# Embeddings kept in DRAM by field, with one store a unit from the queue of the loads

**Trace summary.** The page is one execution under the profiler, slowest core; times in us unless marked ns, Lnnn a source line. Parts: engine busy times, 40 slices in busy tenths (PEclk is TensorE's granted clock), DMA queues, the critical chain, the costliest instruction groups (busy, mean ns, idle before and its releaser), DMA issues.

```text
span 208.1 us, 4516 instructions
## 1 busy us (share of the span) xinstructions
PE 179.2 (86%) x1790; PEld 121.4 (58%) x1790; DVE 146.1 (70%) x107; ACT 79.8 (38%) x277; POOL 101.4 (49%) x100
## 2 busy tenths in 40 slices
PE   0094939966989598999999999999999998899995
PEld 0082838763646374657676676766667675556541
DVE  1004680894979895979999999998999979610213
ACT  3000333463271526263617545364454545620310
POOL 3777777787878787887878777500000000000000
PEclk9999696999999999999999999999999999999999
DMA  4375767658589494968869699599679300000000
GB/s 109 79 171 133 229 166 179 157 146 213 166 224 257 94 256 88 274 141 220 232 134 274 143 245 242 122 251 260 143 196 283 102 3 0 0 3 0 0 0 0
DMA packets 30630, 30.88 MB, mean 148 GB/s; under 512 B 16817, under 2 KB 24113, under 8 KB 30610
## 3 DMA queue, kind: packets, MB, share of 16 engines
q1 hardware_dynamic: 14674, 28.25, 49.5%
q10 hardware_dynamic: 12864, 1.55, 5.5%
q0 software_dynamic: 3072, 0.79, 4.0%
HBM read 29.01 MB, written 1.57 MB: 147 GB/s over the span
## 4 chain that ended last, share of the span: by engine, by line
PE 42%; POOL 24%; DMA 15%; issue 8%; DVE 4%; ACT 3%; SPq 2%; ACTq 2%; DVEq 0%
POOL emb L205 24%; PE x_ps L327 19%; DMA x_rows<-emb 8%; DMA ax<-x_rows 4%; PE ps L361 4%; PE x_ps L303 4%; PE x_ps L431 3%; DVE z L233 3%; PE ring L315 3%; PE x_ps L414 3%; PE ring L368 2%; ACT bd L491 2%; DMA emb<-table,idx_sb 2%; PE ring L425 2%; PE ps L347 1%
## 5 line engine op out<-in xcount | busy, mean ns | idle before, releaser
L233 DVE TENSOR_TENSOR z<-ring,ax 128x2048 f32<-128x2048 f32 (+1 forms) x54 | 108.2, 2046 | 19.6 <-PE ring L315 19.6
L205 POOL DMA_INDIRECT emb<-table,idx_sb x96 | 101.2, 1054 | 31.7 <-issue 29.0
L327 PE MATMUL x_ps<-z,w_sb 128*64 128x256 f32 (+1 forms) x864 | 96.6, 368 | 14.1 <-ACT x_sb L446 10.3
L327 PEld LDWEIGHTS x_ps<-z,w_sb 128*64 128x64 f32 x864 | 60.9, 142 | 40.6 <-ACT x_sb L446 15.3
L219 DVE TENSOR_TENSOR z<-ax,rx 128x1536 f32<-128x1536 f32 (+1 forms) x18 | 28.5, 1582 | 15.8 <-DMA rx<-x_rows 11.8
L491 ACT ACTIVATE bd<-ps,mask_sb 128x96 f32<-128x96 f32 (+1 forms) x144 | 35.4, 438 | 0.3 <-PE ps L338 0.2
L446 ACT ACTIVATE x_sb<-x_ps 128x256 f32<-128x256 f32 (+1 forms) x36 | 13.3, 369 | 54.0 <-PE x_ps L303 36.7
L303 PE MATMUL x_ps<-z,w_sb 128*64 128x256 f32 (+1 forms) x216 | 24.3, 361 | 0.4 <-DVE z L219 0.4
L315 PE MATMUL ring<-x_sb,sel_sb 32*128 32x256 f32 (+1 forms) x288 | 18.9, 377 | 1.7 <-ACT x_sb L446 0.9
L303 PEld LDWEIGHTS x_ps<-z,w_sb 128*64 128x64 f32 x216 | 15.3, 141 | 6.8 <-DVE z L219 1.0
L446 ACT ACTIVATE g_sb<-ps 128x416 f32<-128x416 f32 (+1 forms) x18 | 8.6, 479 | 26.1 <-PE ps L361 24.9
(11 more groups left out here) (31 smaller groups left out, 44.1 us busy)
## 6 DMA issues: line engine op xcount, KB each, us to landing
ax<-x_rows SPq DMA_DIRECT2D x23, 384.0 KB
rx<-x_rows SPq DMA_DIRECT2D x23, 384.0 KB
rx<-x_rows SPq DMA_DIRECT2D x18, 192.0 KB
ax<-x_rows SPq DMA_DIRECT2D x18, 192.0 KB
emb<-table,idx_sb POOLq DMA_INDIRECT x96, 2.5
w_sb<-w SPq DMA_DIRECT2D x2, 384.0 KB, 5.0
x_rows<-emb ACTq DMA_DIRECT2D x14, 48.0 KB, 3.6
x0c<-x_rows SPq DMA_DIRECT2D x14, 48.0 KB
```

The lines of the kernel that those rows point to most:

```text
L205: nc.gpsimd.indirect_dma_start(out=emb[:, g, :], out_offset=None, in_=table[:, :], in_offset=bass.IndirectOffsetOnAxis(ap=idx_sb[:, g:g + ...
L233: nc.vector.tensor_tensor(z2[:, u % 2, i, 0:J * n * D].rearrange("p (j s n) -> p j s n", j=J, s=2), right[:, :, :, 0:n // 2 * D], left, AL ...
L327: mm = nc.tensor.matmul(x2_ps[s * H:(s + 1) * H, 0:ns], w1_sb[:, i, j], z2[:, u % 2, i, at], start=(i == 0 and j == 0), stop=(i == I - 1 a ...
```

**Old kernel.**

| what | before |
|---|---|
| median time of 3 runs (lowest, highest) | 211.18 us (210.45, 211.61) |
| the profiled execution's own time | 209.91 us |
| its span | 208.1 us |
| TensorE busy | 179.2 us, 86% |
| VectorE busy | 146.1 us, 70% |
| GpSimd busy | 101.4 us, 49% |
| ScalarE busy | 79.8 us, 38% |
| mean granted clock of TensorE | 0.984 |

**Task.**

```python
def _cin_forward(X0, Ws):          # X0: (512, 24, 16)
    Xk = X0
    outs = []
    for W in Ws:                   # three layers of 64
        H_prev = Xk.shape[1]
        Wr = W.reshape(F_, H_prev, W.shape[1])
        Xk = jnp.einsum('bfd,bhd,fho->bod', X0, Xk, Wr)
        outs.append(Xk.sum(axis=2))
    return jnp.concatenate(outs, axis=1)
...
e = jnp.stack([tbl_0[ids[:, 0]], ..., tbl_23[ids[:, 23]]], axis=1)
z = _cin_forward(e, (W0, W1, W2))
h = jnp.concatenate([z, dense_ctx], axis=1)
h = jnp.maximum(h @ W_top1 + b_top1, 0.0)
h = jnp.maximum(h @ W_top2 + b_top2, 0.0)
y = h @ W_top3
```

**Modification.** The scratch holds X0 field by field. The gathers' index table is permuted to suit, and one transfer a unit stores it all. ScalarE issues the stores of units 0 to 3, SyncE those from unit 4 on, each in front of that unit's loads. A unit is loaded with four transfers for `rx`, three for `ax`, and one for `x0i`, which comes in the order that TensorE turns, so that ScalarE's sort goes. On TensorE the outer sums of unit u-2 and the turn of X0 of unit u come ahead of the products of unit u. Layer 1 runs two units ahead from unit 5 on. The constants and the core of the diff:

```diff
-SWITCH = 7
+SWITCH = 5
-START_STORES = {0: 3, 1: 4, 6: 9, 7: 10, 8: 11}
-MID_STORES = {4: 7, 5: 8, 8: 12, 9: 13, 10: 14, 11: 15, 12: 16, 13: 17}
-END_STORES = {2: 5, 3: 6}
-PIECES = [1] + [2] * 3 + [4] * 3 + [2] * 11
-AXB, RXB, XCB = 4, 3, 6
+AXB, RXB, X0B = 4, 3, 4
...
-            if 0 in parts:
-                eng.dma_start(dst[0], src).then_inc(stored[u], 16)
-            if 1 in parts:
-                eng.dma_start(dst[1][:, :, 0:2 * D], src[:, :, D:3 * D]).then_inc(stored_again[u], 16)
-                eng.dma_start(dst[1][:, :, 2 * D:3 * D], src[:, :, 0:D]).then_inc(stored_again[u], 16)
+            src = emb[:, first:first + I * nb].rearrange("p (i b) d -> p i (b d)", i=I)
+            dst = x0_rows[u][0:F * n * D].rearrange("(i p x) -> p i x", i=I, x=nb * D)
+            eng.dma_start(dst, src).then_inc(stored[u], 16)
...
+                def by_v(i, first, end):
+                    row = 8 * i + first if 8 * i + first < F else 0
+                    src = rows[row:row + end - first].rearrange("v (a n) -> v a n", a=1)
+                    sp.dma_start(rx[first * U:end * U, u % RXB, i * m:(i + 1) * m],
+                                 src.to_broadcast([end - first, U, m])).then_inc(rx_in[u % RXB], 16)
+                def by_u(i):
+                    src = rows[i * U:(i + 1) * U].rearrange("(a u) n -> a u n", a=1)
+                    sp.dma_start(ax[:, u % AXB, i * m:(i + 1) * m],
+                                 src.to_broadcast([V, U, m])).then_inc(ax_in[u % AXB], 16)
+                if u > FIRST_STORES:
+                    store(sp, u)
+                sp.wait_ge(stored[u], 16)
+                if u >= RXB:
+                    sp.wait_ge(z1_done, u - RXB + 1)
+                by_v(0, 0, V)
+                by_v(1, 0, V)
+                by_v(2, 0, U)
+                by_v(2, U, V)
+                if u >= AXB:
+                    sp.wait_ge(z2_done, products(u - AXB, I - 1))
+                for i in range(I):
+                    by_u(i)
+                if u >= X0B:
+                    sp.wait_ge(x0_turned, u - X0B + 1)
+                k = F * SIZES[u] // GB
+                sp.dma_start(x0i[0:k, u % X0B], rows.rearrange("f (q n) -> (f q) n", n=GB * D))\
+                    .then_inc(x0i_in[u % X0B], 16)
...
+                if u >= 2:
+                    outer_sums(u - 2)
+                x0_by_column(u)
                 if SWITCH < u < LAST:
                     main1(u + 1)
                 main2(u, 0)
-                if u >= 2:
-                    outer_sums(u - 2, u)
...
                 if SWITCH < u < LAST:
                     x1_copy(u + 1)
-                x0_sort(u)
-                if u >= 2:
-                    g_copy(u - 2)
-                if u in MID_STORES:
-                    store(act, MID_STORES[u])
+                bd_build(u)
+                if u >= 1:
+                    x2t_copy(u - 1)
+                if u == 0:
+                    store(act, FIRST_STORES)
```

More of the change, by code:

```diff
@@ L26 @@
 ROW = UB * I * D
+BO = 16
+BY_V, BY_U = I + 1, I
 COLS = B * F // 128
-AXB, RXB, XCB = 4, 3, 6
+AXB, RXB, X0B = 4, 3, 4
 GB = 8
@@ L44, in products, with landed @@
         return I * u + i + 1
-    def landed(u, buffers):
-        return 16 * sum(PIECES[w] for w in range(u % buffers, u + 1, buffers))
+    def landed(u, buffers, transfers):
+        return 16 * transfers * (u // buffers + 1)
     with ExitStack() as ctx:
@@ L79, in dlrm_tower @@
         rx = sb("rx", [128, RXB, ROW])
-        x0c = sb("x0c", [U * 4, XCB, GB, I, D])
-        x0i = sb("x0i", [I * 32, GB, D])
+        x0i = sb("x0i", [F * UB // GB, X0B, GB * D])
         z1 = sb("z1", [128, 2, I, NU])
@@ L106, in dlrm_tower @@
         stored = [sem("stored_%d" % u) for u in range(UNITS)]
-        stored_again = [sem("stored_again_%d" % u) for u in range(UNITS)]
         ax_in = [sem("ax_in_%d" % b) for b in range(AXB)]
         rx_in = [sem("rx_in_%d" % b) for b in range(RXB)]
-        x0c_in = [sem("x0c_in_%d" % b) for b in range(XCB)]
+        x0i_in = [sem("x0i_in_%d" % b) for b in range(X0B)]
         w0_ready = sem("w0_ready")
@@ L113, in dlrm_tower @@
         rep_done, z2_done, l2_done, x2_copied = sem("rep_done"), sem("z2_done"), sem("l2_done"), sem("x2_copied")
-        x0i_zeroed, x0_sorted, x0_turned, x2_turned, x2t_copied, bd_done = (
-            sem("x0i_zeroed"), sem("x0_sorted"), sem("x0_turned"), sem("x2_turned"), sem("x2t_copied"), sem("bd_done"))
+        x0_turned, x2_turned, x2t_copied, bd_done = (
+            sem("x0_turned"), sem("x2_turned"), sem("x2t_copied"), sem("bd_done"))
         g_done, g_copied = sem("g_done"), sem("g_copied")
@@ L125, in rows_of, with store @@
         def rows_of(u):
-            m = SIZES[u] * I * D
-            return x0_rows[u][0:V * m].rearrange("(v m) -> v m", m=m)
-        def store(eng, u, parts=(0, 1)):
+            m = SIZES[u] * D
+            return x0_rows[u][0:F * m].rearrange("(f m) -> f m", m=m)
+        def store(eng, u):
             n = SIZES[u]
-            eng.wait_ge(gathered[u], 16 * I * n // 16)
+            nb = n // BO
+            eng.wait_ge(gathered[u], 16 * I * nb)
             first = STARTS[u] * F // 128
-            src = emb[:, first:first + I * n // 16].rearrange("p (h i) d -> p h (i d)", i=I)
-            dst = rows_of(u).rearrange("(c h a) (b n) -> c (a b) h n", c=2, h=n // 16, b=n)
-            if 0 in parts:
-                eng.dma_start(dst[0], src).then_inc(stored[u], 16)
-            if 1 in parts:
-                eng.dma_start(dst[1][:, :, 0:2 * D], src[:, :, D:3 * D]).then_inc(stored_again[u], 16)
-                eng.dma_start(dst[1][:, :, 2 * D:3 * D], src[:, :, 0:D]).then_inc(stored_again[u], 16)
+            src = emb[:, first:first + I * nb].rearrange("p (i b) d -> p i (b d)", i=I)
+            dst = x0_rows[u][0:F * n * D].rearrange("(i p x) -> p i x", i=I, x=nb * D)
+            eng.dma_start(dst, src).then_inc(stored[u], 16)
         @block.sync
@@ L186, in _ @@
             sp.dma_start(w1_sb[:], w1).then_inc(w1_in, 16)
-            store(sp, 0, parts=(1,))
             for u in range(UNITS):
@@ L214, in layer1 @@
                 m = n * I * D
-                dve.wait_ge(rx_in[u % RXB], landed(u, RXB))
-                dve.wait_ge(ax_in[u % AXB], landed(u, AXB))
+                dve.wait_ge(rx_in[u % RXB], landed(u, RXB, BY_V))
+                dve.wait_ge(ax_in[u % AXB], landed(u, AXB, BY_U))
                 if u >= 2:
                     dve.wait_ge(l1_done, u - 1)
-                nc.vector.tensor_tensor(z1[:, u % 2, :, 0:n * D].rearrange("p i (b d) -> p i b d", d=D),
-                                        ax[:, u % AXB, 0:m].rearrange("p (b i d) -> p i b d", i=I, d=D),
-                                        rx[:, u % RXB, 0:m].rearrange("p (b i d) -> p i b d", i=I, d=D),
+                nc.vector.tensor_tensor(z1[:, u % 2, :, 0:n * D],
+                                        ax[:, u % AXB, 0:m].rearrange("p (i x) -> p i x", i=I),
+                                        rx[:, u % RXB, 0:m].rearrange("p (i x) -> p i x", i=I),
                                         ALU.mult).then_inc(z1_done, 1)
@@ L229, in layer2 @@
                         dve.wait_ge(l2_done, u - 1)
-                left = ax[:, u % AXB, 0:n * I * D].rearrange("p (b i d) -> p i b d", i=I, d=D)[:, i]
-                left = left.rearrange("p (a b) d -> p a b d", a=1).to_broadcast([128, J, n, D])
+                left = ax[:, u % AXB, i * n * D:(i + 1) * n * D].rearrange("p (a s x) -> p a s x", a=1, s=2)
+                left = left.to_broadcast([128, J, 2, n // 2 * D])
                 right = ring[:].rearrange("p (s h) (j n) -> p (h j) s n", s=2, j=2)
@@ L332, in x0_by_column @@
             def x0_by_column(u):
-                pe.wait_ge(x0_sorted, u + 1)
+                k = F * SIZES[u] // GB
+                pe.wait_ge(x0i_in[u % X0B], landed(u, X0B, 1))
                 if u >= 1:
                     pe.wait_ge(bd_done, u)
-                if u >= 2:
[L337 to L340, removed]
+                nc.tensor.transpose(ps7[:, 4 * GC:4 * GC + k], x0i[0:k, u % X0B], eye_sb[0:k, 0:k])\
+                    .then_inc(x0_turned, 1)
             def x2_by_column(u):
@@ L349, in x2_by_column, with outer_sums @@
                 tp.then_inc(x2_turned, 1)
-            def outer_sums(u, built):
+            def outer_sums(u):
                 groups = SIZES[u] // 16
-                pe.wait_ge(bd_done, built)
+                pe.wait_ge(bd_done, min(u + 2, UNITS))
                 pe.wait_ge(x2t_copied, u + 1)
@@ L385, in _ @@
                 main2(u, 0)
-                if u >= 2:
-                    outer_sums(u - 2, u)
-                if u == LAST:
+                if u >= 1:
                     x2_by_column(u - 1)
-                    x0_by_column(u)
                 main2(u, 1)
@@ L394, in _ @@
                 if u < LAST:
-                    if u >= 1:
-                        x2_by_column(u - 1)
-                    x0_by_column(u)
```

(42 more changed lines are left out.)

**Predicted.** TensorE, at 9.14 us a unit, was taken to bound the full pipeline. From 211.2 us, less 8 for ScalarE's copies, plus 2.5 for first-unit issues and 2 at unit 5, came 207.7, say 207.5 us, range 202 to 214.

**Outcome.** Change in run time: +8.8%.

The changed kernel takes 229.48 us (median of 4 runs, 228.08 to 230.12) against 210.81 us before: a ratio of 1.0877, with a 95% interval of 1.0808 to 1.0947. It is 18.7 us slower.

The account below looks back on a forecast made before the run.

Parts of the forecast that it names:

- strongest way to a slower kernel: Loads' queue: store, landing and loads take 10 us, pacing some ten units; 9 us added, 216 us; slower at all: chance 0.27.
- The round on the loads' queue: Per unit of 32: 5.9 us of data plus 3 us for store landing and new issue, 8.9 us, under TensorE's 9.14.
- The smaller loads: Loads' queue, eight loads a unit: 1.62 MB a unit still moves in 5.9 us, from the queue's earlier busy time.
- ScalarE's stores and sort gone: Ahead of layer 2's matmuls: most of TensorE's 10.3 us idle for ScalarE's copies goes, say 8 us won.
- Five more issues ahead of the first unit: SyncE, first unit: five more loads on the path at about 0.5 us each, about 2.5 us lost.
- Some 2 us lost where layer 1 goes two ahead: Layer 1 at unit 5: its data isn't there yet when it goes two ahead, some 2 us lost.

**Why the prediction was wrong.**

The main cause of the 18.7 us: SyncE issues a unit's store behind the loads of the unit before, waits for it to land and only then issues the unit's own loads. The store lands only when the loads ahead of it have, so a round is store, landing and loads one after the other. It takes 10.73 us and paces the whole kernel, where before one unit followed the next after 9.04 us, at TensorE's pace. With the same transfers in the same queue, but the loads reading the store of one unit earlier so that they don't wait for the one just ahead, the kernel took 208.77 us instead of 229.48. With nothing changed in the kernel before but that SyncE issues the stores, it took 223.67 us instead of 210.24.

The prediction named this as its strongest way to a slower kernel, with 10 us a round and 216 us, and held it for the less likely case. Even that was too little: the round was longer, and it paced the fourteen units of 32 samples and not some ten. Point by point:

- **The round on the loads' queue, put at 8.9 us, just under TensorE's 9.14.** This is the step that failed. Its size was wrong: it measured 10.73 us. The 8.9 us were 5.9 us for the data, from the queue's busy time before, and 3 us for a store landing and a new issue, for which no row was read. In the changed kernel's round from 107.5 us on, the DMA engines moved 218 GB/s for 7.0 us, with 1.5 us of 19 GB/s ahead and 2.5 us of 74 GB/s behind. That is 11.0 us, with 4.0 us of start and run-out for the 3 reckoned and 7.0 us of full flow for the 5.9. The kernel before had such rounds, one unit's loads at a time, from 80.53 to 116.81 us, and they took 9.07 us: 264 GB/s for 6.0 us in the first of them (82 to 88 us), and the store issued 1.4 us after the first load (the changed kernel: 5.0 us). With that kernel's larger loads and only the stores moved behind them, rounds took 10.35 us. So 1.3 us came with the store's place behind the loads and 0.4 us with the rest of the change; the 1.3 us are a lower bound, since the 9.07 us were at TensorE's pace and the queue may have been able to do better. A sum that ends 0.24 us under the pace of another engine, with a guess of 3 us in it, has no margin.
- **The smaller loads were taken to cost the queue no more than the old ones.** They cost some. With the stores back on ScalarE the loads' queue carried loads and constants alone, as in the kernel before: 28.23 MB in 19,378 packets took 0.549 x 210.3 = 115.5 us of its 16 engines, against 28.25 MB in 14,674 packets and 103 us before. That is 12% more, 6.6 us a unit instead of 5.9. It isn't the main cause, as the rounds of 10.35 us with the old loads show.
- **ScalarE's stores and sort gone, 8 us won.** The wait went and the gain did not come. In the changed kernel, the 10.3 us that layer 2's matmuls waited for ScalarE's copies are gone, but the matmuls wait 10.9 us for VectorE instead. Even with the round trip taken away, the kernel came out at 208.77 us against 210.24, 1.5 us won and not 8. The trace of that run points to two places where the rest went. One is a longer unit: TensorE needs 9.32 us a unit there without idle time (layer 1's matmuls start at 100.46 us and, six units on, at 156.36), where the kernel before took 9.05 us (101.76 and 156.07); over twelve units from 60 us on that is an estimated 3.2 us. The other is a stretch at the lower clock around unit 4 (below). The kernel before had a shorter one; from the mean granted clocks, 0.975 of a span of 207.2 us and 0.984 of 208.1, the difference is an estimated 1.9 us. Neither was tried by itself, and why the new order of the same matmuls takes longer stays open.
- **Five more issues ahead of the first unit, 2.5 us lost.** Right in sign, too large: layer 1 of unit 0 starts at 16.99 us instead of 15.83, and by unit 3 the changed kernel is 3.9 us ahead (34.37 against 38.22).
- **Some 2 us lost where layer 1 goes two ahead.** VectorE waited 6.65 us there, ahead of unit 7, and then 1.4 to 3.0 us ahead of each later unit. While loads pace, working two ahead puts VectorE's wait for a unit in front of work that was ready: with layer 1 one ahead throughout the time was 225.03 us, 4.5 us less than in the changed kernel.

The Trainium skill's page "DMA: Bandwidth & Descriptors", section "Anatomy of one DMA — SWDGE (gpsimd) path", gives a single transfer that GpSimd issues a fixed cost of about 2.0 us, most of it the receipt of the last write. The stores here are issued by ScalarE and SyncE, so they don't test that figure, but they are of its size where little is ahead of them: in the changed kernel, ScalarE's four of 24 KB landed 1.7 to 2.4 us after their issue, SyncE's of 48 KB, behind a unit's loads, 5.4 us in the median. The same page, section "Two DMAs through the same engine are not ordered", says that a transfer which reads what another wrote has to wait for the other's completion; so the wait as such can't simply be dropped, and what can be changed is which store it is for. No run here shows what happens without it.

**What to carry to other kernels.**

A store, its landing and the loads that depend on it, issued in turn by one engine, make a round in which one waits for the other; size it from issue to landing in a trace, with start and run-out, and not from the busy time of the queue alone. Put another unit's work between a store and the wait on it. Issued from another engine, before the loads and not behind them, the stores cost 0.5% here (211.66 us); storing one unit ahead was run only with the rows of the unit before (208.77 us). When a round comes out within some per cent of the pace of the limiting engine, count it as a coin toss and not as hidden.

**What the runs showed of the hardware.**

TensorE's granted clock fell after waits. In the run whose loads read one unit back, TensorE ended its work at about 40.2 us, stood idle for 3.96 us for layer 1 of unit 4, and then worked at about half its clock, at the lower of its two levels of 1.2 and 2.4 GHz, to about 54 us. The view by stretches of that run (the third value from the end is the granted clock):

```profile
27.00:42.00 15.00, 12.43 (x201) 10.21 (x197) 9.61 (x11) 6.38 (x31) 11.65 (x12) 1.00 0.73 170
42.00:48.00 6.00, 3.37 (x16) 1.76 (x20) 3.09 (x3) 0.38 (x1) 4.78 (x5) 0.61 0.59 149
48.00:54.00 6.00, 6.00 (x51) 4.29 (x45) 4.39 (x2) 1.68 (x8) 4.47 (x6) 0.54 1.09 226
54.00:60.00 6.00, 5.52 (x57) 3.20 (x53) 4.30 (x4) 1.54 (x6) 4.78 (x5) 1.00 1.09 229
```

The twelve matmuls of a layer 1 took 2.83 us in that stretch and 1.52 us at full clock (at 137.72 us), so TensorE lost more than the 4 us of the wait. In the changed kernel the same matmuls came after 2.86 us of waiting, and the granted clock was 0.68 from 44 to 46 us, 0.50 to 48 us and 0.97 to 50 us. The kernel before had such a stretch as well: after the 3.31 us at 30.47 the clock was 0.65 to 32 us and 0.50 to 33.75 us.

SyncE needs about 0.6 us to issue a load whether it moves 128 KB or 256 KB: among the changed kernel's loads of unit 16, from 161.05 us on, 0.60 us for the second of 256 KB, and 0.61 and 0.59 us for the two of 128 KB behind it. Eight loads and a store are 5.5 us of issue a unit (107.51 to 112.97 us in the changed kernel), half of its round.
